# Two-layer graph attention: the order of work at the end of a layer

### What is the reference?

```python
h = relu(layernorm(x))
for l in range(L):
    Q, K, V = h @ WQ[l], h @ WK[l], h @ WV[l]          # (N, H, DH)
    Eh = edge_attr @ WE[l]                              # (E, H, DH)
    s = sum(K[src] * Q[dst] * Eh, -1) / sqrt(DH)
    score = exp(clip(s, -5, 5))
    wV = segment_sum(V[src] * score, dst)
    Z = segment_sum(score, dst)
    h1 = layer_norm(h + (wV / (Z + 1e-6)) @ WO[l] + bO[l], g1[l], be1[l])
    ffn = relu(h1 @ W1[l] + b1[l]) @ W2[l] + b2[l]
    h = layer_norm(h1 + ffn, g2[l], be2[l])
return x + h
```

### Which lines change?

In the last pass of a layer, TensorE now sums group 1 ahead of the last projection of edges (that of the 3 tiles of group 3) instead of behind it; it no longer turns the next layer's first one-hot there, but at the end of the first pass without edges. The K, V and Q projection of the last but one node item moves from between the last two sums to behind the last sum. The 512-node item's attention projection goes ahead of the older item's hidden projection. ScalarE writes group 1's sums and widens group 2's one-hot ahead of group 2's exponentials, and in the last group widens ahead of the copy of `h2_t`. VectorE builds the next layer's first two one-hots behind the division of the last sums, and does two steps of a first norm in group 2. In every norm, and in the four batches ahead of layer 0, the reciprocal root takes 12 steps and not 13: the factor -0.5 is folded into the first product of each Newton round.

```diff
--- before.py
+++ after.py
@@ -341,7 +341,7 @@
 
         ZERO_FILLS = 4
         DIVIDE_STEPS = 2
-        RSQRT_STEPS = 4 + 3 * NEWTON
+        RSQRT_STEPS = 3 + 3 * NEWTON
         NORM_STEPS = 1 + 4 + RSQRT_STEPS + 3 + 1
         G_STEPS = 9
         block = ctx.enter_context(nc.Block())
@@ -748,19 +748,25 @@
                         wb = PAIR if first else w
                         if not edges and first:
                             sum_group(RING - 1, (l + 1) * GROUPS - 1, LAST_TILES)
+                            if l + 1 < L:
+                                project_kvq(l, b - 1, b, PAIR)
                             turn_h1(b, PAIR)
                             pe.wait_ge(h1_t_ready, done(b))
                             turn_attn(m, w)
+                            project_attn(l, m, m - 2, w)
                             project_hidden(l, b, PAIR)
-                            project_attn(l, m, m - 2, w)
                             project_ffn(l, b, PAIR)
+                            turn_onehot(0, (l + 1) * GROUPS)
                             return
                         for s in range(RING):
                             n = l * GROUPS + 4 * i + s
                             if edges:
                                 here, following = (LAST_TILES if last_pass and k == RING - 1 else TILES for k in (s, s + 1))
                                 spread_query(l, i, s, n, here)
-                                turn_onehot(s + 1, n + 1, following)
+                                if not (last_pass and s == RING - 1):
+                                    turn_onehot(s + 1, n + 1, following)
+                                if last_pass and s == RING - 2:
+                                    sum_group(s - 1, n - 1)
                                 if not (last_pass and s == RING - 1):
                                     project_edges(l, i + (s + 1) // RING, (s + 1) % RING, n + 1, following)
                             if second and s == 0:
@@ -774,13 +780,13 @@
                                 project_kvq(l, b - 1, b, PAIR)
                             if second and (edges or not first) and s == 3 and l + 1 < L:
                                 turn_h2(b, wb)
-                            if edges and not (start and s == 0):
+                            if edges and not (start and s == 0) and not (last_pass and s == RING - 2):
                                 sum_group(s - 1, n - 1)
                             if second and s == 0:
                                 project_hidden(l, b, wb)
                             if first and s == 1:
                                 project_attn(l, m, m - 2, w)
-                            if second and (edges or not first) and s == 3 and l + 1 < L:
+                            if second and (edges or not first) and s == 3 and l + 1 < L and not last_pass:
                                 project_kvq(l, b, m if first else b, wb)
 
                     project_edges(l, 0, 0, l * GROUPS)
@@ -1024,13 +1030,15 @@
                             copy_h1_t(b, PAIR)
                             copy_attn_t(m, w)
                             relu_hidden(l, b, PAIR)
+                            copy_onehot_t(0, (l + 1) * GROUPS)
                             return
                         for s in range(RING):
                             n = l * GROUPS + 4 * i + s
                             here, following = (LAST_TILES if last and k == RING - 1 else TILES for k in (s, s + 1))
                             ending = last and s == RING - 1
                             if edges:
-                                copy_onehot_t(s + 1, n + 1, following)
+                                if not ending:
+                                    copy_onehot_t(s + 1, n + 1, following)
                                 if not (last and s >= 2):
                                     load_window(l, firsts[s + 3], s, n + 2)
                                 if first and s == 0:
@@ -1038,8 +1046,11 @@
                                 if not last:
                                     fetch_rows(l, t, RING * j + s)
                                 if ending:
+                                    widen_onehot(s, n, here)
                                     if l + 1 < L:
                                         copy_h2_t(b, wb)
+                                if last and s == RING - 2:
+                                    write_sums(l, firsts[s], s - 1, n - 1)
                                     widen_onehot(s, n, here)
                                 exp_scores(s, n, here)
                             if second and s == 0:
@@ -1049,9 +1060,9 @@
                             if second and s == 3 and l + 1 < L and (edges or not first) and not ending:
                                 copy_h2_t(b, wb)
                             if edges:
-                                if not (start and s == 0):
+                                if not (start and s == 0) and not (last and s == RING - 2):
                                     write_sums(l, firsts[s], s - 1, n - 1, start and s == 1)
-                                if not ending:
+                                if not (last and s >= RING - 2):
                                     widen_onehot(s, n, here)
                                 load_attr(4 * i + s + RING, s, n + RING)
                             if second and s == 0:
@@ -1128,13 +1139,11 @@
                     return v.tensor_scalar(bits, ssq.bitcast(I32), 1, None, ALU.logical_shift_right)
                 if k == 2:
                     return v.tensor_scalar(y.bitcast(I32), bits, -1.0, RSQRT_MAGIC, ALU.mult, ALU.add)
-                if k == 3:
-                    return v.tensor_scalar(half, ssq, -0.5, None, ALU.mult)
-                if (k - 4) % 3 == 0:
-                    return v.tensor_tensor(ssq, y, y, ALU.mult)
-                if (k - 4) % 3 == 1:
-                    return v.tensor_tensor(ssq, ssq, half, ALU.mult)
-                return v.scalar_tensor_tensor(y, ssq, 1.5, y, ALU.add, ALU.mult)
+                if (k - 3) % 3 == 0:
+                    return v.scalar_tensor_tensor(half, y, -0.5, y, ALU.mult, ALU.mult)
+                if (k - 3) % 3 == 1:
+                    return v.tensor_tensor(half, half, ssq, ALU.mult)
+                return v.scalar_tensor_tensor(y, half, 1.5, y, ALU.add, ALU.mult)
 
 
             def chunk(c):
@@ -1396,11 +1405,11 @@
 
 
 
-            SECOND_NORM_BY = {1: (0, 0, 0, 1, 2, 4, 6, 10), 2: (11, 13, 14, 16, 18, 20, 22, 22)}
-            FIRST_NORM_BY = {2: (0, 0, 0, 0, 0, 0, 0, 4), 3: (5, 7, 9, 11, 13, 15, 17, 22)}
-            SECOND_NORM_BY_END = {1: (0, 0, 0, 1, 3, 6, 10, 22)}
-            FIRST_NORM_BY_END = {3: (22,) * 8}
-            assert SECOND_NORM_BY[2][-1] == NORM_STEPS and SECOND_NORM_BY_END[1][-1] == FIRST_NORM_BY_END[3][0] == NORM_STEPS
+            SECOND_NORM_BY = {1: (0, 0, 0, 1, 2, 4, 6, 10), 2: (11, 13, 14, 16, 18, 20, 21, 21)}
+            FIRST_NORM_BY = {2: (0, 0, 0, 0, 0, 0, 0, 4), 3: (5, 7, 9, 11, 13, 15, 17, 21)}
+            SECOND_NORM_BY_END = {1: (0, 0, 0, 1, 3, 6, 10, 21)}
+            FIRST_NORM_BY_END = {2: (0, 0, 0, 0, 0, 2, 2, 2), 3: (NORM_STEPS,) * 8}
+            assert SECOND_NORM_BY[2][-1] == NORM_STEPS and SECOND_NORM_BY_END[1][-1] == NORM_STEPS
             assert LAST_TILES <= TILES // 2 and FIRST_NORM_BY[3][-1] == NORM_STEPS
 
             def steps_at(by, s, gap):
@@ -1425,6 +1434,8 @@
                         if not edges:
                             if first:
                                 divide_sums(m, w)
+                                for s in range(2):
+                                    build_onehot(RING * i + s, s, (l + 1) * GROUPS + s)
                                 first_norm(l, i - LAG, m, w, range(5 + RSQRT_STEPS))
                                 second_norm(l, i - LAG - 1, b, wb, range(1), kept)
                                 first_norm(l, i - LAG, m, w, range(5 + RSQRT_STEPS, NORM_STEPS))
@@ -1459,11 +1470,14 @@
                                 build_carry_onehot(4 * i + s + 1, s + 1)
                                 clip_logits(n, tiles)
                                 messages(j, s, n, tiles)
-                                build_onehot(4 * i + s + 2, s + 2, n + 2)
                             else:
-                                build_onehot(4 * i + s + 2, s + 2, n + 2, LAST_TILES if last_pass and s == 1 else TILES)
-                                items(4)
+                                if not (last_pass and s == RING - 2):
+                                    build_onehot(4 * i + s + 2, s + 2, n + 2, LAST_TILES if last_pass and s == 1 else TILES)
+                                if not last_pass or s != RING - 2:
+                                    items(4)
                                 clip_logits(n, tiles)
+                                if last_pass and s == RING - 2:
+                                    items(4)
                                 items(5)
```

### What does the profiler show before the change?

The page is one execution under the profiler, slowest core; times in us unless marked ns, Lnnn a source line. Parts: engine busy times, 40 slices in busy tenths (PEclk is TensorE's granted clock), DMA queues, the critical chain, the costliest instruction groups (busy, mean ns, idle before and its releaser), DMA issues.

```text
span 3966.8 us, 95692 instructions
## 1 busy us (share of the span) xinstructions
PE 3014.7 (76%) x21512; PEld 2860.7 (72%) x21512; DVE 2394.7 (60%) x7919; ACT 1044.3 (26%) x2426; POOL 2884.5 (73%) x3060
## 2 busy tenths in 40 slices
PE   6777787777887777777867778777777777787776
PEld 5776777777777767677757777777777777776775
DVE  5566666566656666666635565666666665656666
ACT  4222222222222222222212222222222222222222
POOL 2777777777777777777647777777777777777774
PEclk8777767777677777767656676666766766767666
DMA  7334333333333333333323333333333333333332
GB/s 220 94 91 128 93 92 93 94 91 93 93 91 96 91 93 92 96 91 94 86 59 88 89 88 90 92 89 90 88 90 91 90 88 90 88 90 91 90 89 61
DMA packets 341927, 371.54 MB, mean 94 GB/s; under 512 B 198274, under 2 KB 240388, under 8 KB 341348
## 3 DMA queue, kind: packets, MB, share of 16 engines
q0 software_dynamic: 97472, 199.82, 18.6%
q10 hardware_dynamic: 196544, 141.18, 13.5%
q1 hardware_dynamic: 47460, 26.67, 2.3%
HBM read 329.28 MB, written 38.07 MB: 93 GB/s over the span
## 4 chain that ended last, share of the span: by engine, by line
POOL 70%; issue 23%; PE 2%; DVE 2%; SPq 1%; DMA 1%; POOLq 1%; ACT 0%; ACTq 0%; DVEq 0%
POOL kv L539 70%; SPq L422 1%; POOLq L537 0%; DMA kv<-kv_table,src_slot 0%; SPq L412 0%; PE acc_bank L674 0%; POOLq L535 0%; PE e_bank L693 0%; PE hid_bank L615 0%; PE q_bank L663 0%; PE q_bank L693 0%; PE nt_bank L686 0%; PE e_bank L654 0%; DVE c_ssq L1157 0%; DMA nsum<-sums 0%
## 5 line engine op out<-in xcount | busy, mean ns | idle before, releaser
L539 POOL DMA_INDIRECT kv<-kv_table,src_slot x3046 | 2880.3, 946 | 1026.9 <-issue 1022.7
L654 PE MATMUL e_bank<-we_sb,attr 128*128 128x128 f32 x3132 | 712.7, 400 | 768.5 <-DVE prod L1357 645.2
L654 PEld LDWEIGHTS e_bank<-we_sb,attr 128*128 128x128 f32 x3132 | 622.3, 295 | 811.1 <-issue 810.3
L663 PE MATMUL q_bank<-q_win,onehot_t 80*128 80x64 f32 x6252 | 964.7, 320 | 15.8 <-issue 15.8
L663 PEld LDWEIGHTS q_bank<-q_win,onehot_t 80*128 80x128 f32 x6252 | 922.8, 234 | 72.2 <-issue 72.2
L1357 DVE TENSOR_TENSOR prod<-kv,e_bank 128x512 f32<-128x512 f32 (+1 forms) x392 | 263.2, 671 | 909.6 <-DMA kv<-kv_table,src_slot 865.5
L674 PE MATMUL acc_bank<-msg,onehot_f 128*80 128x68 f32 x6252 | 752.1, 298 | 0.0
L674 PEld LDWEIGHTS acc_bank<-msg,onehot_f 128*80 128x80 f32 x6252 | 725.3, 214 | 0.0
L872 ACT CAST onehot_t<-t_bank 80x1024 f32<-80x1024 bf16 x393 | 394.6, 1004 | 760.7 <-PE t_bank L647 570.6
L879 ACT ACTIVATE iota_bank<-clip 128x32 f32<-128x32 f32 x392 | 78.8, 201 | 1616.6 <-DVE clip L1379 1212.4
L1387 DVE TENSOR_TENSOR msg<-kv,iota_bank 128x512 f32<-128x512 f32 (+1 forms) x392 | 262.2, 669 | 226.8 <-ACT iota_bank L879 222.5
(11 more groups left out here) (137 smaller groups left out, 2277.8 us busy)
## 6 DMA issues: line engine op xcount, KB each, us to landing
sp_kv<-kv_table SPq DMA_DIRECT2D x8192, 0.5 KB
attr<-in_edge_attr_t ACTq DMA_DIRECT2D x396, 256.0 KB
kv<-kv_table,src_slot POOLq DMA_INDIRECT x3046
act_kv<-kv_table ACTq DMA_DIRECT2D x2048, 0.5 KB
sums<-carry ACTq DMA_DIRECT2D x392, 21.2 KB
q_win<-q_table ACTq DMA_DIRECT2D x392, 20.0 KB
sums<-zeros SPq DMA_DIRECT2D x8, 850.0 KB, 8.3
nsum<-sums ACTq DMA_DIRECT2D x94, 68.0 KB
```

The costliest lines, as they stand in the source:

```text
L539: nc.gpsimd.indirect_dma_start(out=kv[:, s, t, :], out_offset=None, in_=kv_table[l][:, :], in_offset=bass.IndirectOffsetOnAxis(ap=src_slot ...
L654: last = pe.matmul(e_bank[:, t::TILES // 2, :], attr[:, s, t * P:(t + 1) * P], we_sb[:, l, :], start=True, stop=True)
L663: last = pe.matmul(q_bank[:, t, :], onehot_t[:, s % 2, t, :], q_win[:, s % 2, :], start=True, stop=True)
```

### How long did it take before?

| | |
|---|---|
| time, median of 3 | 3974.54 us (3965.46, 3974.54, 3974.55) |
| the profiled execution: time, span | 3968.65 us, 3966.8 us |
| PE busy | 3014.7 us (76%) |
| DVE busy | 2394.7 us (60%) |
| ACT busy | 1044.3 us (26%) |
| POOL busy | 2884.5 us (73%), of it the gathers of L539 2880.3 us in 3046 instructions, 946 ns each |
| issue time ahead of the gathers | 1022.7 us |
| gathers issued | 65.8 to about 1970 us (layer 0), 2019.9 to 3924 us (layer 1) |

### What happened to the run time?

New time over old: 0.9985, so close to no change.

The kernel with the change takes 3968.76 us (median of 20, 3961.14 to 3971.85) against 3974.55 us (median of 20, 3965.46 to 3976.83): 5.8 us less, ratio 0.9985 with a 95% interval of 0.9978 to 0.9992. That is a real gain, and smaller than the 9.4 us of the forecast's sum. The profiled execution took 3961.14 us with a span of 3959.3 us, 7.5 us less than the span before.

What follows compares the result with a forecast made beforehand. Gathers on GpSimd were taken to fill over 90% of the span, so gains come only where they stand still. Terms 3.9 + 3.0 + 0.9 + 0.8 + 0.8 sum to 9.4 us; forecast 3965 us, range 3957 to 3972.

Steps and rivals of the forecast that it cites:

- the forecast's sum: Whole kernel: 3.9 + 3.0 + 0.9 + 0.8 + 0.8 = 9.4 us gained, 0.24%.
- The rest of the reordering: Layer ends: the next one-hot's turn leaves the chain, 0.85 us; in layer 0 ScalarE's queue limits what the moved projection gives.
- the shorter norm: Each rsqrt step takes 0.20 us: 0.8 us from the chain at the layer ends, 0.8 us ahead of layer 0.
- the gain would hardly stand out: Executions of the kernel before spread over 9 us by themselves; chance 0.70 for a result within 0.3%.
- The ends of the layers: Carry after group 2 copied about 3.0 us earlier in either layer, with 0.9 us more in layer 0, so 3.9 there.
- the move of group 1's sum: Layer ends: the sum fits TensorE's idle time ahead of the last key product, taking 2.13 us off the chain.
- ScalarE's queue: Layer 0's end: it binds once the projection goes; carry copies 3.17 us apart before, 2.29 in layer 1, giving 0.9 more.
- The attention projection ahead of the hidden one: Last item: it no longer waits behind the hidden projection, its input being ready some 0.45 us earlier; 0.9 us over both layers.
- the stream of gathers: GpSimd's gathers and issue time, over 90% of the span: untouched, and steps taken from VectorE during them worth nothing.
- The other side that the forecast named: Next layer's start: late gather restart eats the gain and 5 us more, 3980 us; chance of slower 0.03.

### Why the prediction held, and which step of it failed

**The main cause.** The kernel became 5.8 us faster because in the last pass of a layer TensorE sums the older group (group 1) ahead of the last edge projection, in time in which it otherwise waits for the key product. That one move, made alone in the kernel before, gave 3.8 us (3963.05 against 3966.81 us, ratio 0.9991, interval 0.9982 to 1.0, which just reaches no gain), and its trace has the stretches between and behind the layers' gathers 3.2 and 2.1 us shorter. With the sum alone put back behind the projection, the changed kernel took 3967.31 us, against 3966.3 us for the kernel before and 3960.5 us for two kernels that keep the sum ahead; part of this loss is ScalarE's new order, which fits only the new place of the sum. The rest of the reordering brings the gain to 5.8 us (3960.5 against 3966.3 us with the old 13-step norm), and the shorter norm adds nothing that can be measured (3966.09 against 3966.3 us when made alone).

**The range.** The forecast was 3965 us with 3957 to 3972 us, most likely within 0.3%. The time is 3968.76 us, 0.15% below before. The sum behind the forecast, 9.4 us, was too large against the 5.8 us measured. That the gain would hardly stand out was wrong: the 9 us of spread came from a single execution of 3965.46 us, and the other 19 of the kernel before lie within 3971.89 to 3976.83 us.

**The ends of the layers: right in place, and nearly in size.** The forecast took 3.9 us from layer 0 and 3.0 us from layer 1 up to the last carry copy. The trace has 12.2 to 8.7 us in layer 0 (3.5 less) and 10.9 to 7.7 us in layer 1 (3.2 less); a second trace of the changed kernel has 7.9 us in both (4.3 and 3.0 less), so a single trace is good to some 0.8 us here. The parts were sized less well than their sum. The forecast gave the move of group 1's sum 2.13 us in either layer; made alone it took 3.2 us from layer 0 and 1.7 us from layer 1. The rest of the reordering then adds 0.3 to 1.1 us in layer 0, where the forecast had 1.8, and 1.3 to 1.4 us in layer 1, where it had 0.85. It said that ScalarE's queue would then hold the two last carry copies 2.3 us apart; they stand 2.26 us (1975.41 and 1977.67 us) and 2.30 us (3924.99 and 3927.29 us) apart. It did not see the next limit, group 2's own messages: with the sum ahead, TensorE waited 0.67 us for them. Nor did it see that the part depends on ScalarE's order: with the sum put back and ScalarE's new order kept, the exponentials came 5.7 us after the last gather instead of 2.3.

**The attention projection ahead of the hidden one: right.** From the product that makes `attn` to the first add behind its projection it was 4.65 us before (3938.84 to 3943.49 us) and is 4.24 us now (3932.24 to 3936.48 us). The term was 0.45 us per layer.

**The shorter norm: worth nothing instead of 1.6 us. This is the step that failed.** The forecast gave the norm 0.8 us ahead of layer 0 and 0.8 us at the two ends, said that the change does not touch the stream of gathers, and put the steps taken from VectorE there at nothing. Made alone, the shorter norm took 3966.09 us against 3966.3 us; the reordering gained 5.8 and 6.0 us with it and 5.8 us without it. Ahead of layer 0 the first gather comes at 65.2 us on average in the five traces with 12 steps and at 66.0 us in the three with 13, the forecast's 0.8 us, though single traces overlap. Inside the streams there is a loss: the five traces with 12 steps have the gathers busy for 2880.7 to 2882.4 us, the three with 13 steps for 2879.1 to 2880.3 us. The mean difference is 1.9 us, and it goes straight into the time, because the pause from one gather to the next stays at 0.30 us whatever the gather's length. It is about what the norm was to give at the start and the ends. The timeline of the changed kernel has such a gather, beside two norm operations and the residual add, which each read two tensors from SBUF; the gather itself reads its row numbers, `src_slot`, from there:

```profile
3916.90 0.29 DVE L1276 TENSOR_TENSOR cen<-cen,norm_sb 128x128 f32<-128x128 f32 x1
3916.96 1.04 POOL L539 DMA_INDIRECT kv<-kv_table,src_slot  x1 [0.30 <-issue]
3917.22 0.29 DVE L1278 TENSOR_TENSOR sq<-cen,norm_sb 128x128 f32<-128x128 f32 x1
3917.55 0.29 DVE L1332 TENSOR_TENSOR x_all<-sq,x_all 128x128 f32<-128x128 f32 x1
...
3918.31 0.94 POOL L539 DMA_INDIRECT kv<-kv_table,src_slot  x1 [0.30 <-issue]
```

It took 1.04 us where the next took 0.94. Over whole traces, 62 to 79 of the 3046 gathers took over 985 ns. All but one to three of them ran beside one of the operations on 128x128 values of a norm or of the adds around it, as some 790 gathers in all do; of the 2250 others only those one to three were so long. Of the 92 gathers beside the add which makes `h_b`, 24, 13 and 18 were long in the three kernels of 13 steps, and 26 to 29 in the five traces with 12. The long ones are 70 to 75 ns above the median of 944 ns on average in the kernels of 13 steps, and 83 to 104 ns in those of 12, in all 4.6 to 5.2 us against 5.9 to 7.5 us: that is where the 1.9 us are. Over 1.1 us, the first gather of the run left aside, came none in the three traces of 13 steps and 2 to 10 in each of the five of 12. The Trainium skill (SBUF — State Buffer, section "SBUF: two separate sides") says that VectorE and GpSimd share one pair of ports under an exclusive lock, that an operation with two SBUF inputs takes it against a GpSimd operation that reads SBUF, and that the loser is fully blocked meanwhile. The traces agree in direction only: of the gathers beside the add that makes `h_b`, 14 to 32% are long, by 0.04 to 0.21 us where the add takes 0.29 us, and the rest are not. Why 12 steps lengthen more gathers is argued and not shown. A norm has as many operations with two inputs as before, so the likely reading is that the shorter norm moves them against the gathers; that the first product of each round is now another instruction is a rival, and no kernel here separates the two.

**The other side that the forecast named did not come.** It feared that the two one-hots built behind the division and the moved K, V, Q projection would delay the gathers' restart. Between the layers 46.0 us pass instead of 50.0; both fit into time in which VectorE and TensorE waited.

**What stays open.** The traces of the changed kernel are 7.5 and 8.5 us shorter than the trace of the kernel before, and the medians say 5.8 and 6.0 us. The interval of 3.2 to 8.7 us (0.9992 and 0.9978 of 3974.55 us) holds both. The kernel before has only one trace, of an execution of 3968.65 us, which is 2.3 and 1.8 us above its medians beside the experiments (3966.3 and 3966.81 us); stretches compared with that trace may look gained by so much, and where that time lies is not known. One loss that comes and goes was seen: in two kernels (the reordering with the old norm, and the changed kernel with ScalarE's exponentials put first) the last store of layer 1 waited 1.1 us longer for the one before it to land. How often it comes was not measured.

### What carries over to other kernels?

When one engine streams without gaps and another runs beside it, a change beside the stream is not free by default: compare the busy time of the stream itself over several traces. Here some seventy of 3046 instructions were on average 70 to 104 ns longer than the rest, and the 1.9 us by which that differed between the two norms is as much as the saved steps were to give on the path. At the end of a pipelined loop, move work whose inputs are long ready in front of the instruction that waits for the newest data, and change every engine's order with it: with ScalarE's order changed and TensorE's left, the kernel took 3967.31 us, no less than the 3966.3 us without any move.

### What did the runs show of the hardware?

Gathers of the same form took 938 to 1157 ns, with a median of 944; the pause between one and the next within a layer was 0.30 to 0.32 us in all eight traces but for two places (0.63 and 0.85 us), so their lengths set the length of the stream. Almost all that took over 985 ns ran beside a wide norm operation on VectorE; VectorE's other work, the products of 128x512 included, left them at their length. Executions of one kernel differed by up to 11 us while the streams of eight traces stayed within 3.2 us in sum (3806.0 to 3809.2 us), so most of that spread lies elsewhere or in executions without a trace. The store of a carry had landed in full 3.21 us after its issue in one trace (3924.64 to 3927.85 us), with 15 of its 16 parts there after 1.47 us; in the changed kernel all 16 were there after 1.47 us (3925.41 to 3926.88 us).
